# Scans over four groups instead of eight, records read seven groups ahead instead of eleven, and GpSimd waiting for its own row slots

## The diff under test

The batch of the scans becomes four groups (16 tiles) instead of eight (32 tiles), so there are 110 batches in a layer and not 55. The masks and the edge records are made 7 groups ahead and not 11; the offsets of the other stages that turn masks and spread values follow. VectorE loads the words of the next step's record directly behind the mask instead of at the start of the next step, except once in 16 steps, and only the quad, no longer slot and block, is checked against its bounds at run time. SyncE no longer opens slots one by one. GpSimd loads the counts of four quads at a time and waits on `slot_free` itself; `slots_open` now only tells that a layer may start. The ring keeps its 16 slots.

```diff
+BATCH_GROUPS = 4
@@ staged_pipeline
-                stage(i, (k + offset) % unroll, turn * (unroll // UN) + (k + offset) // UN)
+                stage(i, (k + offset) % unroll, turn * (unroll // BATCH_GROUPS) + (k + offset) // BATCH_GROUPS)
@@
-    NBATCH = NG // UN
-    TILES = UN * G
-    LOOK, VALUES, TURNED, ADDED = 11, 9, 10, 2
+    NBATCH = NG // BATCH_GROUPS
+    TILES = BATCH_GROUPS * G
+    LOOK, VALUES, TURNED, ADDED = BATCH_GROUPS + 3, BATCH_GROUPS + 1, BATCH_GROUPS + 2, 2
@@ group_words
-                min_val=0, max_val=NQ - 1, skip_runtime_bounds_check_because=None if waited_against else IN_RANGE)
-            return [nc.s_assert_within(w, min_val=0, max_val=n - 1, skip_runtime_bounds_check_because=IN_RANGE)
-                    for w, n in zip(words, (NB, NQ, RING, NB, NB, RING)[low:high])]
+                skip_runtime_bounds_check_because=IN_RANGE)
+            return [nc.s_assert_within(w, min_val=0, max_val=n - 1,
+                                       skip_runtime_bounds_check_because=None if i == waited_against else IN_RANGE)
+                    for i, (w, n) in enumerate(zip(words, (NB, NQ, RING, NB, NB, RING)[low:high]))]
@@ stream_rows, SyncE
-                def open_slot(i, k, turn):
-                    if past(i, RING):
-                        groups = sp.value_load(done_of[0:1, at(i - RING)], min_val=1, max_val=NG)
-                        sp.wait_ge(slot_free, groups + layer * NG)
-                        sp.sem_inc(slots_open, 1)
-                software_pipeline(sp, NQ, TURN, [(12, load_idx), (0, relay), (3, open_slot)])
+                software_pipeline(sp, NQ, TURN, [(12, load_idx), (0, relay)])
                 if 1 <= layer < L:
                     load_first_turns(sp)
                     sp.wait_ge(slot_free, (layer + 1) * NG)
-                    sp.sem_inc(slots_open, RING)
+                    sp.sem_inc(slots_open, 1)
@@ stream_rows, GpSimd: gather
-                    pool.wait_ge(slots_open, q0 + i + 1)
-                    stand_alone(pool, "pool")
+                    if isinstance(i, int) and i == 0:
+                        pool.wait_ge(slots_open, layer + 1)
+                        stand_alone(pool, "pool")
+                    if layer == 0 and isinstance(i, int) and i == RING:
+                        pool.wait_ge(tables_loaded, 48)
+                    if past(i, RING):
+                        if k % G == 0:
+                            _, now["done"] = nc.values_load_multi_w_load_instructions(
+                                done_of[0:1, span(i - RING, min(G, NQ - i) if isinstance(i, int) else G)],
+                                engines=(pool.engine,), min_val=1, max_val=NG)
+                        pool.wait_ge(slot_free, now["done"][k % G] + layer * NG)
+                        stand_alone(pool, "pool")
@@ VectorE: fetch and make_mask
+                def step_words(s):
+                    return group_words(dve, s + LOOK, 1, 4, waited_against=0)
...
-                    now["quad"], now["slot"], now["late_block"] = group_words(dve, s + LOOK, 1, 4, waited_against=True)
+                    now["quad"], now["slot"], now["late_block"] = now.pop("next", None) or step_words(s)
...
                                                    op0=ALU.add, op1=ALU.is_equal).then_inc(edges_made, 1)
+                    if (k - LOOK) % AHEAD != AHEAD - 1:
+                        now["next"] = step_words(i - LOOK + 1)
```

More of the change, by code:

```diff
@@ L173, in gnn_kernel @@
     HW = L + 1
-    assert PREP % UN == 0 and NG + LOOK + ADDED < ROWS <= NR and AHEAD == 2 * UN and AHEAD >= LOOK + ADDED + 3
-    assert NG + 8 <= NR and NB < 64 and QT <= P and LAST % G == 0 and UN == BATCH and TILES == 32
+    assert PREP % UN == 0 and NG + LOOK + ADDED < ROWS <= NR and AHEAD % (2 * BATCH_GROUPS) == 0 and AHEAD >= LOOK + ADDED + 3
+    assert NG + 8 <= NR and NB < 64 and QT <= P and LAST % G == 0 and UN == BATCH and TILES <= 32
     assert ET % (2 * CH) == 0 and P % ED == 0 and CQ * G * ED == GE and NQ % CQ
@@ L483, in gnn_kernel, with group_words @@
         IN_RANGE = "the tables' entries are counts of quads and blocks, clamped where they are made"
-        def group_words(eng, r, low, high, waited_against=False):
+        def group_words(eng, r, low, high, waited_against=None):
             _, words = nc.values_load_multi_w_load_instructions(
                 group_rows[0:1, at(r), low:high].rearrange("a g w -> a (g w)"), engines=(eng.engine,),
-                min_val=0, max_val=NQ - 1, skip_runtime_bounds_check_because=None if waited_against else IN_RANGE)
-            return [nc.s_assert_within(w, min_val=0, max_val=n - 1, skip_runtime_bounds_check_because=IN_RANGE)
-                    for w, n in zip(words, (NB, NQ, RING, NB, NB, RING)[low:high])]
+                skip_runtime_bounds_check_because=IN_RANGE)
+            return [nc.s_assert_within(w, min_val=0, max_val=n - 1,
+                                       skip_runtime_bounds_check_because=None if i == waited_against else IN_RANGE)
+                    for i, (w, n) in enumerate(zip(words, (NB, NQ, RING, NB, NB, RING)[low:high]))]
         def order_word(eng, j):
@@ L1006, in _ @@
                     pool.wait_ge(rows_stored, 16 * NB * (layer - 1))
+                now = {}
                 def gather(i, k, turn):
@@ L1064, in place_of @@
             def place_of(k):
-                return (k // UN) % 2, (k % UN) * G
+                return (k // BATCH_GROUPS) % 2, (k % BATCH_GROUPS) * G
             turned_bank = [bank[r][:, 0:GE // 2].bitcast(BF16) for r in range(2)]
@@ L1139, in top_by_tile @@
                 def top_by_tile(i, k, b):
-                    if k % UN:
+                    if k % BATCH_GROUPS:
                         return
@@ L1184, in shift_edges @@
                     n = 2 if first else 1
-                    dve.wait_ge(values_spread, g0 + i + UN)
+                    dve.wait_ge(values_spread, g0 + i + BATCH_GROUPS)
                     dve.wait_ge(tops_turned, b0 + b + 1)
@@ L1363, in spread_values @@
                     pe.wait_ge(mask_copied, g0 + i + 1)
-                    if k % UN == 0 and again(i, AHEAD):
+                    if k % BATCH_GROUPS == 0 and again(i, AHEAD):
                         pe.wait_ge(scan_chain, (b0 + b - 1) * SCAN_LINKS)
@@ L1377, in turn_edges @@
                     edge = room.edge[:, r, :, :]
-                    pe.wait_ge(edges_made, 2 * (g0 + i + UN))
-                    if again(i, UN):
+                    pe.wait_ge(edges_made, 2 * (g0 + i + BATCH_GROUPS))
+                    if again(i, BATCH_GROUPS):
                         pe.wait_ge(scan_chain, (b0 + b) * SCAN_LINKS)
@@ L1405, in sum_change @@
                     r, t = place_of(k)
-                    if k % UN == 0:
+                    if k % BATCH_GROUPS == 0:
                         pe.wait_ge(scan_chain, (b0 + b + 1) * SCAN_LINKS)
@@ L1814, in _ @@
                 quads_before, quads_long_before = counts_f[:, 7, :], counts_f[:, 8, :]
-                for lag in (0, 1, 12, 2, 6, 13):
+                for lag in (0, 1, LOOK + 1, 2, 6, LOOK + ADDED):
                     c.link(nc.vector.tensor_scalar_add(numbers, group_no[:, :], -float(lag)))
@@ L1821, in _ @@
                                                        op0=ALU.mult))
-                    if lag in (0, 1, 12):
+                    if lag in (0, 1, LOOK + 1):
                         c.link(nc.vector.tensor_mul(crossed, crossed, by_group(step)))
                         c.link(nc.vector.reduce_sum(shared, crossed, AX.X))
-                        to = {0: quads, 1: quads_before, 12: quads_long_before}[lag]
+                        to = {0: quads, 1: quads_before, LOOK + 1: quads_long_before}[lag]
                         c.link(nc.vector.tensor_sub(to, numbers, shared))
@@ L1830, in _ @@
                         c.link(nc.vector.tensor_scalar_min(blocks_done, blocks_done, float(NB - 1)))
-                        c.link(nc.vector.tensor_copy(rows_i[:, :, {2: 4, 6: 0, 13: 3}[lag]], blocks_done))
+                        c.link(nc.vector.tensor_copy(rows_i[:, :, {2: 4, 6: 0, LOOK + ADDED: 3}[lag]], blocks_done))
                 c.link(nc.vector.tensor_tensor(out=fresh_f, in0=quads, in1=quads_before, op=ALU.not_equal))
@@ L1984, in fetch @@
                 def fetch(j):
-                    now["quad"], now["slot"], _, now["block"] = group_words(act, j + 2, 1, 5, waited_against=True)
+                    now["quad"], now["slot"], _, now["block"] = group_words(act, j + 2, 1, 5, waited_against=0)
                 def place_rows(i, k, turn):
```

## What the kernel has to compute

```python
def _gat_layer(x, src, dst, ea, W, We, a_src, a_dst, a_edge, b, n):
    h = x @ W
    e = ea @ We
    s = (h @ a_src)[src] + (h @ a_dst)[dst] + e @ a_edge
    s = jax.nn.leaky_relu(s, NEG_SLOPE_ATT)
    smax = jax.ops.segment_max(s, dst, num_segments=n)
    ex = jnp.exp(s - jax.lax.stop_gradient(smax)[dst])
    denom = jax.ops.segment_sum(ex, dst, num_segments=n)
    alpha = ex / denom[dst]
    return jax.ops.segment_sum(h[src] * alpha[:, None], dst, num_segments=n) + b
# five such layers: x0 first; layers 1 to 3 are mixed with x0 through mid_ws and a leaky
# relu; the last gives the result that is added to x. Then, on the normalized sum:
e = (h[dst] - h[src]) @ theta_w.T + h[src] @ phi_w.T
e = relu(bn(e)) ; e = relu(bn(e @ fc1_w.T))
x = x + relu(segment_sum(e, dst) / max(count, 1) + h)
```

## Where the time went without the edit

| | before |
|---|---|
| median of 3 runs | 14278.36 us |
| profiled execution, its time | 14281.15 us |
| profiled execution, its span | 14279.4 us |
| GpSimd busy | 9627.9 us (67%) |
| of that, gathers at L1015 | 9066.0 us, 9384 of them, 966 ns each, idle before them 3812.3 us |
| TensorE busy | 9265.6 us (65%) |
| VectorE busy | 7195.4 us (50%) |
| ScalarE busy | 6190.7 us (43%) |
| masks at L1125 on VectorE | 1656.9 us, 2200 of them, idle before them 3673.9 us, of it 3039.3 us "issue" |

### One profiled run, no edit

How to read it: one execution, slowest core, us unless ns; L and a number is a source line. 1 busy time by engine, 2 the same in 40 slices (tenths; PEclk the granted TensorE clock), 3 DMA queues, 4 the chain that set the end, 5 groups by cost and what they waited for, 6 DMA issues and landing times. The chain is left out here.

```text
span 14279.4 us, 325430 instructions
## 1 busy us (share of the span) xinstructions
PE 9265.6 (65%) x66133; PEld 8198.9 (57%) x66134; DVE 7195.4 (50%) x24813; ACT 6190.7 (43%) x17506; POOL 9627.9 (67%) x10336
## 2 busy tenths in 40 slices
PE   5888888555566455666455556455556555566999
PEld 4888888444555444555455555445554455554599
DVE  5555555444445344445344444344445344445888
ACT  2444444334444334444344444334444222224887
POOL 2777665577776577776677775777774777773166
PEclk6555555555556555566555666555566777878999
DMA  6222221222222222222222222222221444445754
GB/s 89 54 51 49 48 45 41 45 54 54 54 53 55 46 54 54 54 54 51 50 54 54 54 54 49 61 54 54 54 53 36 105 110 113 114 115 168 237 147 137
DMA packets 1978506, 1026.52 MB, mean 72 GB/s; under 512 B 1607645, under 2 KB 1661116, under 8 KB 1977535
## 3 DMA queue, kind: packets, MB, share of 16 engines
q0 software_dynamic: 300288, 630.00, 17.8%
q1 hardware_dynamic: 1589416, 256.23, 11.9%
q10 hardware_dynamic: 87848, 131.57, 2.6%
HBM read 875.68 MB, written 142.21 MB: 71 GB/s over the span
## 5 line engine op out<-in xcount | busy, mean ns | idle before, releaser
L1015 POOL DMA_INDIRECT rows<-node_table,idx x9384 | 9066.0, 966 | 3812.3 <-issue 3004.0
L1438 PE MATMUL bank<-rows,hx 128*128 x14080 | 3245.9, 402 | 1189.1 <-DVE acc L1249 1158.2
L1438 PEld LDWEIGHTS bank<-rows,hx 128*128 128x128 f32 x14080 | 2806.8, 296 | 1449.4 <-issue 1393.2
L1125 DVE SCALAR_TENSOR_TENSOR work<-lane_row,group_base,dst_of 128x512 bf16<-128x512 f32 x2200 | 1656.9, 753 | 3673.9 <-issue 3039.3
L1511 ACT ACTIVATE hx<-hx 128x1 f32<-128x1 f32 x1760 | 356.2, 202 | 4342.9 <-DVE hx L1229 4289.7
L1505 ACT ACTIVATE hx<-work,hx 128x128 f32<-128x128 bf16 x7040 | 2223.5, 386 | 27.7 <-ACT hx L1519 23.6
L1355 PE MATMUL bank<-half_ident,work 128*128 128x128 bf16 x8800 | 1230.0, 288 | 1107.5 <-DVE work L1125 730.8
L1355 PEld LDWEIGHTS bank<-half_ident,work 128*128 128x128 bf16 x8800 | 736.0, 124 | 1327.7 <-DVE work L1125 775.1
L1495 ACT ACTIVATE hx<-bank 128x512 bf16<-128x512 bf16 x1760 | 1016.1, 577 | 234.6 <-PE bank L1355 213.0
L2042 PE MATMUL bank<-ident,work 128*128 128x128 f32 x1760 | 586.1, 333 | 814.8 <-DVE spare L2069 454.2
L2230 POOL TENSOR_SCALAR spare<-lane_row,edge_dst 128x128 f32<-128x128 f32 x880 | 535.6, 619 | 681.7 <-DVE edge_dst L2311 426.5
(11 more groups left out here) (393 smaller groups left out, 14947.3 us busy)
## 6 DMA issues: line engine op xcount, KB each, us to landing
rows<-edge_features SPq DMA_DIRECT2D x831, 256.0 KB, 2.8
rows<-node_table,idx POOLq DMA_INDIRECT x9384
edge_features<-work ACTq DMA_DIRECT2D x440, 256.0 KB
work<-in_edge_attr SPq DMA_DIRECT2D x48, 256.0 KB, 7.6
node_table<-acc ACTq DMA_DIRECT2D x147, 65.0 KB
idx<-sources_by_quad SPq DMA_DIRECT2D x150, 32.0 KB
node_table<-hx SPq DMA_DIRECT2D x7, 458.5 KB, 4.0
node_table<-hx SPq DMA_DIRECT2D x1, 3209.5 KB
```

Source lines behind the costliest of these rows:

```text
L1015: nc.gpsimd.indirect_dma_start(rows[:, s, q * TW:(q + 1) * TW], None, tables[layer % 2], bass.IndirectOffsetOnAxis(ap=idx[:, half, s, q:q ...
L1125: nc.vector.scalar_tensor_tensor(out=mask[:, k, :].rearrange("p (q c) -> p q c", c=P), in0=lanes_by_tile, scalar=base_of(i), in1=quad_dst( ...
L1438: ins = nc.tensor.matmul(bank[4 + r][:, 0:P + 1], room.weighted[:, r, q * P:(q + 1) * P], rows[:, at(slot), q * TW:q * TW + P + 1].rearran ...
```

## Timing with the edit

Slower: a run takes 0.85% more time than it did.

The kernel after takes 14400.93 us (median of 8 runs, 14396.43 to 14402.89) against 14279.7 us before in the same session: ratio 1.0085, 95% interval 1.0074 to 1.0096. It is slower by about 121 us, and outside the predicted range. The profiled execution has a span of 14401.3 us against 14279.4 us.

What follows compares the result with a forecast made beforehand. GpSimd's gathers were taken to bound the kernel from layer 1 on, the consumers layer 0. Drain 75 us and slot waits some 40 us gave about 115 us less, layer 0 nearly even: 14170 us, range 13980 to 14370 us.

Steps and rivals of the forecast that it cites:

- The gathers are about 11700 us, which the change leaves.: From layer 1 on: 9384 gathers of 0.94 us plus 0.30 us issue need about 11700 us, unchanged.
- Drain: four steps fewer at each layer end, 75 us less.: At five layer ends: four steps fewer each, at an estimated 3.7 us per step, saving 75 us.
- Layer 0 nearly even.: Layer 0, consumer-bound: consumer up to 75 us dearer, against 50 to 120 us of GpSimd's waits saved.
- more free slots would carry GpSimd through a scan: Layer 0: slots held for eight groups, not twelve, let GpSimd run on, worth 50 to 120 us of waits.
- The consumer comes out near 33 us for eight groups in layers 1 to 4.: Layers 1 to 4: consumer near 33 us per eight groups, GpSimd 35.5 us on average, so GpSimd stays the bound.
- Slot waits of layers 1 to 4 give some 40 us.: Layers 1 to 4: less GpSimd waiting for slots, some 40 us of the 330 us.
- The other side, GpSimd's own loads not hidden, near 14480 us.: GpSimd: some 560 loads at 0.5 us unhidden, layer 0 dearer by 75 us; slower by over 0.2%, chance 0.26.

## Looking back

### Why the prediction was wrong

The forecast was 14170 us, 110 us faster; the kernel takes 14400.9 us, 121 us slower than before. The main cause is the batch of four groups with its second scan per eight groups. With the batch put back to eight, and everything else of the change kept, the kernel took 14269.8 us, level with before (0.9992, 0.9982 to 1.0001). What the batch of four took away, 131 us, is by the traces 107 us in layer 0 and 151 us at the ends of layers 1 to 4, less 117 us that these layers won between their first and last gathers (141 us, as far as the profiled executions are apart). The rest of the change won 111 us in layer 0, 83 us at the layer ends and 22 us at the very end, and lost 197 us again in layers 1 to 4: 222 us of longer gathers, less 25 us of waits for slots that went away.

Against the forecast's own sum, term by term: the layer ends were to give 75 us and cost 68 (76 with the end of layer 0), the largest miss; the gathers were to stay as they were and cost 89; the waits for slots in layers 1 to 4 were to give 40 and gave 8; layer 0 was to be even and gave 4; and 22 us came at the very end that the sum didn't have. So the steps that failed most are the drain and the gathers.

**"The gathers are about 11700 us, which the change leaves."** This step failed, and it was a term that the sum didn't have. The 6256 gathers of layers 1 to 4 took 6061 us before and 6150 us after. A gather of 0.94 us that starts while VectorE's mask is running takes up to 1.48 us, and 0.1 to 0.3 us behind a mask's start it lost 411 ns on average, 428 times after and 89 times before (418 ns). With the batch of eight and the mask in four instructions of about 0.3 us each, a gather that started 0.20 us behind the mask's start took 0.95 us, the gathers' time beyond 0.944 us each fell from 367 to 75 us, and those four layers got 284 us shorter. The hint stood in the trace of before, where some gathers took 1.2 to 1.4 us beside the usual 0.94; I took the mean of a row and didn't ask why it wasn't the minimum.

The Trainium skill, page "SBUF — State Buffer", section "Who interferes with whom", states that VectorE instructions with two SBUF inputs contend with a GpSimd instruction that reads SBUF, and that the shared ports are an exclusive lock. The traces agree: the mask, with two inputs in SBUF, holds up gathers, which read their indices there, and the accumulation (346 to 349 ns, one input in a PSUM bank) was running at the start of 307 gathers after the change, of which 2 took over 1.0 us. A third instruction bears it out: once in the kernel VectorE adds `bias_last` to 6272 columns of `x`, both in SBUF, and the gather that starts inside it takes 6.85 us:

```profile
10894.10 6.68 DVE L1132 TENSOR_TENSOR x<-x,bias_last 128x6272 f32<-128x6272 f32 x1
10894.75 6.85 POOL L1025 DMA_INDIRECT rows<-node_table,idx  x1 [0.30 <-issue]
```

Here a gather that started 0.23 us into a 0.75 us mask was 0.39 us longer than 0.94, and this one, 0.65 us into 6.68 us, 5.91 us longer, so in both the wait ended about 0.1 us before the instruction's recorded end. Which of the gather's reads or writes is held isn't shown by any run.

**"Drain: four steps fewer at each layer end, 75 us less."** This failed in its sign and is the largest miss. The ends of layers 1 to 4 rose by 68 us. The shorter reading did take steps off, but only until shortly before the end: in layer 1, 242 groups were still to be added when quad 200 had been gathered before the change and 237 after, 43 and 40 at quad 370, and then 22 and 23 at the last one, quad 390. Over those last 20 quads the consumers of the kernel after got through 17 groups, those of before through 21, and with the change kept but the batch of eight put back they got through 23. In the kernel after six of eight steps hold a part of a scan and not three. Each group that was left then took 4.92 us and not 4.42 (first to last of them). With the batch of eight and the words behind the mask it was 3.80 us each, with 19 left, and layer 1's end was 87 us and not 126. So the forecast counted the steps at the steady distance and at the price of a plain one, where the layer's last stretch set both.

**"Layer 0 nearly even."** Right in size (4 us shorter), but by luck, since two large terms cancelled: 111 us won by the rest of the change together and 107 us lost again by the batch of four, both from the run with the batch of eight. Of the 111 us only 26 go with the place of the load (with the batch of eight, layer 1 starts at 2509 us with the words loaded behind the mask and at 2535 us with them at the start of the step); the other 85 go with one check for three and GpSimd's own waits, which weren't tried apart at this batch size. My reason, that more free slots would carry GpSimd through a scan, isn't what shows: with the batch of eight, at eleven groups ahead, layer 0 was the faster one.

**"The consumer comes out near 33 us for eight groups in layers 1 to 4."** Right in size: 32.4 us by the starts of masks in one batch whose steps wait for no rows. In part that is luck: there a scan adds 6.3 us to its three steps and not the 8 us of the forecast, and a plain step got 0.2 us shorter (2.7 to 2.5 us) and not 0.8. And the margin to GpSimd's 35.5 us was as thin as it looks. With the words loaded at the start of the step the kernel took 14800.1 us, with a mask dearer by 0.4 us, 14861.6 us.

**"Slot waits of layers 1 to 4 give some 40 us."** Mis-sized: there were only 25 us of them, and 17 us stayed. Most of the 330 us lay in layer 0, which the same paragraph had said.

**The other side, GpSimd's own loads not hidden, near 14480 us.** By its own terms (280 and 75 us against 115) it comes to 14520 us. The time did end on that side, but not for that reason: the gap of 0.30 us between gathers is unchanged, and with SyncE opening the slots again the kernel took 14420.7 us, 20 us more.

**Not in the prediction: 22 us behind the last gather.** All kernels with the change in `group_words` have them. In the last pass ScalarE's own loads shrank with the bounds checks. Timeline of ScalarE in the last pass, before:

```profile
12509.02 0.20 ACT L1994 ACTIVATE edge_dst<-dst_of 128x4 f32 x1 [3.12 <-PE bank L2044]
...
12513.32 0.20 ACT L1994 ACTIVATE edge_dst<-dst_of 128x4 f32 x1 [3.07 <-DVE work L2082]
```

and after:

```profile
12508.84 0.20 ACT L2010 ACTIVATE edge_dst<-dst_of 128x4 f32 x1 [2.41 <-DMA edge_features<-work]
...
12512.41 0.20 ACT L2010 ACTIVATE edge_dst<-dst_of 128x4 f32 x1 [2.35 <-DMA edge_features<-work]
```

The pause in front of ScalarE's first instruction of a group is 2.4 us and not 3.1, so a group takes 3.6 us and not 4.3, and the consumer stands closer to the last gather when it comes. That the checks are the reason was read from the traces and the edit and wasn't run alone.

What stays open: the batch of four and the reading of seven ahead came together in every run, since the buffers of edge records are two batches deep; how the cost splits between them wasn't tried. And how many gathers a given step hits isn't explained by the place of the load alone: the gathers' time beyond 0.944 us each was 145 us before, 286 us with a batch of eight and the words, with one check, at the start, and 233 and 242 us with a batch of four with either place. It may follow from how the step's pace falls against the 1.25 us of the gathers; no run tried that.

### What to carry to other kernels

The work left when the producer ends is set by the last stretch of a pass: if the consumers can't keep up there, the backlog grows again whatever the reading distance was before, and a dearer step adds to the count and to the price of each. Price every term of a pipeline at the steps where the consumer is the bound (here layer 0 and the ends), and treat a gather that isn't at its minimum as a question: find which VectorE instruction is running at its start, and cut that into shorter ones if VectorE has room. Room is the condition: the same split took 14270 us to 14041 us with three scan steps in eight, and 14401 us to 14862 us with six.

### What the runs showed of the hardware

- A gather's exposure to VectorE is only at its start: of the masks that began within the gather's own time, 1435 of 1436 before and 1215 of 1219 after left it within 50 ns of 0.944 us.
- Inside a mask of 0.75 us the gather is held for what is left of the mask, less about 0.1 us: after the change 467, 368, 281, 169 and 64 ns for gathers that start in the second to sixth tenth of a microsecond of the mask, and nothing after that. In the first tenth only 6 of 50 were held.
- VectorE's reads of three words with a check each take 1.57 us in front of a mask, with one check 1.0 to 1.07 us, so two checks cost about 0.5 us. Put behind the mask they nearly vanish: 428.9 us of "issue" over 2200 masks and not 3039.3.
- GpSimd takes loads, adds and waits of its own for four quads without any gap beyond the 0.30 us in layers 1 to 3.
- A mask of 128x512 takes 0.75 us in one instruction and 1.13 us in four.
